# A four-layer graph network kernel: negated softmax arguments, and other orders of the recurrent steps and of the last pieces

## The diff under test

The softmax works on negated scores. The mask value becomes +1e30, the two columns `W @ a` are negated as they are copied to `w3x`, the leaky ReLU takes a minimum where it took a maximum, and the row minimum goes straight to the exponent as its bias, with scale -1. The separate negation of the row maximum goes. The step order, the EARLY tables and the four CLOSING lists get other orders of the same steps and pieces.

```diff
-MASKED = -1e30
+MASKED = 1e30
...
 STEP_ORDER = """
-1A0.0 1A1.0 1A3.0 1A2.0 1A4.0 2A0.0 1A5.0 2A1.0 2A0.1 1B2.0 2A2.0 2A1.1 3A0.0 2A2.1 1B1.0 1B0.0 1A7.0 3A0.1
-2B0.0 1B3.0 1A6.0 3A0.2 2B1.0 1B5.0 2B0.1 2A3.0 3A1.0 1B6.0 2B1.1 2A3.1 1B4.0 3A1.1 1B7.0 3A2.0 2B2.0 3B0.0
-3A2.1 4A0.0 3A1.2 3A2.2 2B2.1 4A0.1 3B0.1 2B3.0 4A1.0 4A0.2 4A1.1 2B3.1 3B0.2 3B1.0 4A1.2 4A0.3 4B0.0 3B2.0
-4A1.3 3B1.1 3B2.1 3B1.2 3B2.2 4B0.1 4B1.0 4B0.2 4B1.1 4B1.2 4B0.3 4B1.3
+1A1.0 1A0.0 1A6.0 1A2.0 1A3.0 2A0.0 1A4.0 1A5.0 2A0.1 2A1.0 2A2.0 1A7.0 2A1.1 1B2.0 2A3.0 2A2.1 3A0.0 2A3.1
+1B7.0 1B3.0 3A1.0 3A0.1 1B5.0 3A2.0 1B0.0 3A1.1 3A2.1 1B1.0 2B1.0 3A0.2 1B6.0 2B0.0 1B4.0 2B1.1 2B0.1 2B3.0
+3A1.2 3A2.2 3B0.0 2B2.0 2B3.1 4A1.0 2B2.1 3B0.1 3B1.0 4A1.1 3B2.0 4A0.0 4A1.2 4A0.1 3B1.1 3B0.2 4A0.2 4A1.3
+4A0.3 3B2.1 4B0.0 3B1.2 3B2.2 4B0.1 4B1.0 4B0.2 4B1.1 4B1.2 4B0.3 4B1.3
 """
...
-EARLY_PE = {(-9, 'end'): (('back', 0),), (-5, 'mid'): (('back', 1),), (-5, 'end'): (('l2_turn', 0),), (-4, 'end'):
-    (('neigh1', 0),), (-3, 'mid'): (('l2_turn', 1), ('back', 2),), (-1, 'end'): (('conv1', 0), ('neigh1', 1),
-    ('l2_turn', 2), ('conv1', 1),)}
+EARLY_PE = {(-8, 'end'): (('back', 0),), (-5, 'mid'): (('back', 1),), (-4, 'end'): (('l2_turn', 0), ('neigh1',
+    0),), (-2, 'mid'): (('l2_turn', 1), ('back', 2),), (-1, 'end'): (('conv1', 0), ('neigh1', 1), ('l2_turn',
+    2), ('conv1', 1),)}
...
 CLOSING_PE = pieces_of("""
...
-attend.12 neigh2.16 scores.14 conv2.16 l3_turn.15 turn_probs.13 values.15 attend.13 l3_turn.16 scores.15
+conv2.16 values.14 attend.12 l3_turn.15 scores.14 turn_probs.13 values.15 attend.13 l3_turn.16 scores.15
 values.16 turn_probs.14 scores.16 attend.14 turn_probs.15 attend.15 turn_probs.16 attend.16
...
 CLOSING_DVE = pieces_of("""
...
-inverse_sum.11 result.10 scores.13 inverse_sum.12 result.11 row_max.13 conv2.15 values.14 stats.15 result.12
-scores.14 conv2.16 stats.16 row_max.14 values.15 inverse_sum.13 result.13 scores.15 values.16 row_max.15
-scores.16 inverse_sum.14 row_max.16 result.14 inverse_sum.15 result.15 inverse_sum.16 result.16
+conv2.14 values.13 inverse_sum.11 inverse_sum.12 stats.14 scores.13 conv2.15 stats.15 result.11 row_max.13
+conv2.16 stats.16 values.14 result.12 scores.14 values.15 row_max.14 inverse_sum.13 scores.15 values.16
+row_max.15 inverse_sum.14 result.13 scores.16 inverse_sum.15 row_max.16 result.14 inverse_sum.16 result.15
+result.16
...
 CLOSING_POOL = pieces_of("""
-add_half.9 gather.12 add_half.10 l3_params.8 l2_params.11 l3_params.9 add_half.11 l2_params.12 gather.13
-gather.14 l3_params.10 l2_params.13 gather.15 add_half.12 l3_params.11 add_half.13 gather.16 l2_params.14
-add_half.14 l3_params.12 l2_params.15 add_half.15 l3_params.13 l2_params.16 l3_params.14 l3_params.15
-add_half.16 l3_params.16
+add_half.9 gather.12 l3_params.8 gather.13 l2_params.11 add_half.10 l3_params.9 gather.14 gather.15
+l2_params.12 l3_params.10 gather.16 add_half.11 l2_params.13 l2_params.14 add_half.12 add_half.13 l3_params.11
+l3_params.12 l2_params.15 add_half.14 add_half.15 l3_params.13 l2_params.16 add_half.16 l3_params.14
+l3_params.15 l3_params.16
 """)
...
                 for i in range(LATE_TILES[g]):
                     last = nc.scalar.activation(tile(late[:, L3_P, par, :], i), tile(late[:, L3_L, par, :], i), ACT.Exp,
-                                                bias=small[:, par, 1, i:i + 1], accum_out=small[:, par, 2, i:i + 1])
+                                                bias=small[:, par, 1, i:i + 1], scale=-1.0, accum_out=small[:, par, 2, i:i + 1])
...
-            nc.vector.tensor_copy(w3x[:, P:P + 2], PS[:, 5, 0:2]).then_inc(s("setup_ps"), 1)
+            nc.vector.tensor_scalar(w3x[:, P:P + 2], PS[:, 5, 0:2], -1.0, None, ALU.mult).then_inc(s("setup_ps"), 1)
...
                 nc.vector.scalar_tensor_tensor(late[:, L3_L, par, 0:width_of(g)], late[:, L3_Z, par, 0:width_of(g)], 0.2,
-                                               late[:, L3_Z, par, 0:width_of(g)], ALU.mult, ALU.max).then_inc(s("l3_l"), 1)
+                                               late[:, L3_Z, par, 0:width_of(g)], ALU.mult, ALU.min).then_inc(s("l3_l"), 1)
                 dve.wait_ge(s("l3_l"), g + 1)
-                nc.vector.tensor_reduce(small[:, par, 4, 0:LATE_TILES[g]], tiles(late[:, L3_L, par, 0:width_of(g)]), AX_X,
-                                        ALU.max).then_inc(s("l3_mx"), 1)
-                dve.wait_ge(s("l3_mx"), g + 1)
-                nc.vector.tensor_scalar(small[:, par, 1, 0:LATE_TILES[g]], small[:, par, 4, 0:LATE_TILES[g]], -1.0, None,
-                                        ALU.mult).then_inc(s("l3_m"), 1)
+                nc.vector.tensor_reduce(small[:, par, 1, 0:LATE_TILES[g]], tiles(late[:, L3_L, par, 0:width_of(g)]), AX_X,
+                                        ALU.min).then_inc(s("l3_m"), 1)
```

More of the change, by code:

```diff
@@ L124 @@
 LATE_POOL = ((3, "add_half"), (0, "gather"), (4, "l3_params"), (1, "l2_params"))
-EARLY_PE = {(-9, 'end'): (('back', 0),), (-5, 'mid'): (('back', 1),), (-5, 'end'): (('l2_turn', 0),), (-4, 'end'):
-    (('neigh1', 0),), (-3, 'mid'): (('l2_turn', 1), ('back', 2),), (-1, 'end'): (('conv1', 0), ('neigh1', 1),
-    ('l2_turn', 2), ('conv1', 1),)}
[L129 to L133, removed]
+EARLY_PE = {(-8, 'end'): (('back', 0),), (-5, 'mid'): (('back', 1),), (-4, 'end'): (('l2_turn', 0), ('neigh1',
+    0),), (-2, 'mid'): (('l2_turn', 1), ('back', 2),), (-1, 'end'): (('conv1', 0), ('neigh1', 1), ('l2_turn',
+    2), ('conv1', 1),)}
+EARLY_ACT = {(-6, 'end'): (('l2_norm', 0),), (-4, 'end'): (('l2_norm', 1), ('l2_ht', 0), ('neigh1', 0),), (-2,
+    'mid'): (('l2_ht', 1),), (-2, 'end'): (('l2_norm', 2),), (-1, 'mid'): (('conv1', 0),), (-1, 'end'):
+    (('neigh1', 1), ('l2_ht', 2), ('conv1', 1),)}
+EARLY_DVE = {(-8, 'end'): (('back', 0), ('stats_in', 0),), (-6, 'end'): (('back', 1),), (-5, 'mid'):
+    (('stats_in', 1),), (-3, 'end'): (('back', 2), ('stats_in', 2),)}
 EARLY_POOL = (("gather", 0), ("gather", 1), ("l2_params", 0), ("add_half", 0), ("gather", 2), ("l2_params", 1),
@@ L176 @@
 CLOSING_PE = pieces_of("""
[L177 to L182, removed]
-attend.12 neigh2.16 scores.14 conv2.16 l3_turn.15 turn_probs.13 values.15 attend.13 l3_turn.16 scores.15
+l2_turn.11 back.12 scores.8 neigh2.10 turn_probs.7 neigh1.11 back.13 conv2.10 l3_turn.9 conv1.11 values.9
+back.14 attend.7 l2_turn.12 neigh2.11 l3_turn.10 scores.9 neigh1.12 turn_probs.8 conv1.12 values.10 conv2.11
+l2_turn.13 scores.10 back.15 neigh2.12 neigh1.13 conv1.13 conv2.12 turn_probs.9 neigh2.13 l3_turn.11 attend.8
+l2_turn.14 values.11 conv2.13 scores.11 l3_turn.12 neigh1.14 turn_probs.10 conv1.14 attend.9 l2_turn.15
+back.16 values.12 attend.10 turn_probs.11 neigh2.14 scores.12 l3_turn.13 neigh1.15 conv2.14 values.13 conv1.15
+l2_turn.16 scores.13 neigh1.16 neigh2.15 conv1.16 conv2.15 attend.11 neigh2.16 l3_turn.14 turn_probs.12
+conv2.16 values.14 attend.12 l3_turn.15 scores.14 turn_probs.13 values.15 attend.13 l3_turn.16 scores.15
 values.16 turn_probs.14 scores.16 attend.14 turn_probs.15 attend.15 turn_probs.16 attend.16
@@ L186 @@
 CLOSING_ACT = pieces_of("""
[L187 to L191, removed]
@@ L192 @@
-probs_t.13 l3_norm.16 l3_ht.16 exponent.14 probs_t.14 exponent.15 probs_t.15 exponent.16 probs_t.16
+exponent.8 neigh1.11 l3_ht.9 l2_norm.12 conv1.11 l3_norm.10 l2_ht.12 l3_ht.10 neigh1.12 neigh2.11 probs_t.8
+l2_norm.13 conv1.12 l2_norm.14 l2_ht.13 exponent.9 neigh1.13 neigh2.12 conv1.13 l3_norm.11 probs_t.9 l3_ht.11
+neigh2.13 l3_norm.12 l2_ht.14 exponent.10 neigh1.14 l2_norm.15 l3_ht.12 probs_t.10 conv1.14 exponent.11
+l2_ht.15 l3_norm.13 probs_t.11 neigh2.14 neigh1.15 l2_norm.16 l3_ht.13 exponent.12 conv1.15 l2_ht.16 neigh1.16
@@ L193 @@
+neigh2.15 conv1.16 l3_norm.14 neigh2.16 l3_ht.14 probs_t.12 l3_norm.15 exponent.13 l3_ht.15 probs_t.13
+l3_norm.16 l3_ht.16 exponent.14 exponent.15 probs_t.14 probs_t.15 exponent.16 probs_t.16
 """)
 CLOSING_DVE = pieces_of("""
-values.8 back.12 stats_in.12 conv2.10 stats.10 values.9 inverse_sum.7 scores.8 row_max.8 back.13 stats_in.13
-result.7 scores.9 inverse_sum.8 conv2.11 stats.11 values.10 back.14 row_max.9 scores.10 stats_in.14 row_max.10
-conv2.12 result.8 inverse_sum.9 stats.12 values.11 scores.11 row_max.11 back.15 stats_in.15 conv2.13 stats.13
@@ L198 @@
-values.12 inverse_sum.10 result.9 back.16 scores.12 stats_in.16 row_max.12 conv2.14 stats.14 values.13
-inverse_sum.11 result.10 scores.13 inverse_sum.12 result.11 row_max.13 conv2.15 values.14 stats.15 result.12
-scores.14 conv2.16 stats.16 row_max.14 values.15 inverse_sum.13 result.13 scores.15 values.16 row_max.15
-scores.16 inverse_sum.14 row_max.16 result.14 inverse_sum.15 result.15 inverse_sum.16 result.16
+values.8 back.12 inverse_sum.7 scores.8 row_max.8 back.13 stats_in.12 conv2.10 stats.10 values.9 back.14
@@ new lines @@
+stats_in.13 scores.9 stats_in.14 values.10 row_max.9 conv2.11 stats.11 scores.10 result.7 row_max.10
```

(4 more changed lines are left out.)

## The program it belongs to

```python
h = relu(layernorm(x)); x = x + L0(h)     # graph convolution with two batch norms
h = relu(layernorm(x)); x = x + L1(h)     # two graph layers, then LSTMs over windows
h = relu(layernorm(x)); x = x + L2(h)     # two graph convolutions, (h_in + h_out) / 2
h = relu(layernorm(x)); x = x + L3(h)     # graph attention

# L1: windows of 1, 2, 3 and 4 tokens; each pass rewrites the last token of its windows
for p in range(1, 5):
    nw = T // p
    wins = h[:, :nw * p, :].reshape(B * nw, p, H)
    last = lstm_last(Wih[p - 1], Whh[p - 1], bih[p - 1], bhh[p - 1], wins)
    h = h.at[:, arange(nw) * p + (p - 1), :].set(last.reshape(B, nw, H))

# L3
Wh = h @ W
e = (Wh @ a1)[:, :, None] + (Wh @ a2)[:, None, :]
e = where(e >= 0, e, 0.2 * e)
e = where(adj == 0, -inf, e)
out = softmax(e, axis=-1) @ Wh
```

## Where the time went without the edit

| | before |
|---|---|
| median of 3 runs | 575.68 us |
| profiled execution: its own time / its span | 578.28 us / 576.5 us |
| TensorE matmul busy | 553.3 us, 96% |
| TensorE weight load busy | 433.6 us, 75% |
| VectorE busy | 469.6 us, 81% |
| ScalarE busy | 441.8 us, 77% |
| GpSimd busy | 163.6 us, 28% |
| mean granted TensorE clock | 0.995 |

### One profiled run, no edit

How to read it: one execution, slowest core, us unless ns; L and a number is a source line. 1 busy time by engine, 2 the same in 40 slices (tenths; PEclk the granted TensorE clock), 3 DMA queues, 4 the chain that set the end, 5 groups by cost and what they waited for, 6 DMA issues and landing times.

```text
span 576.5 us, 9655 instructions
## 1 busy us (share of the span) xinstructions
PE 553.3 (96%) x2927; PEld 433.6 (75%) x2927; DVE 469.6 (81%) x1339; ACT 441.8 (77%) x918; POOL 163.6 (28%) x268
## 2 busy tenths in 40 slices
PE   6999899999999999999999999999989999999995
PEld 5554344898887888888888889777667878787883
DVE  6997687899768999998878778787478989878885
ACT  4998894999878788879676675675669787878873
POOL 3442402233730000000000002231266656556430
PEclk9999999999999999999999999999999999999997
DMA  7300000120000000000000000000000000001011
GB/s 247 128 2 1 1 1 1 27 121 2 2 1 0 1 1 2 0 1 1 2 1 0 1 1 2 0 1 1 1 0 20 20 36 22 36 2 38 20 57 55
DMA packets 5666, 12.30 MB, mean 21 GB/s; under 512 B 752, under 2 KB 1392, under 8 KB 5488
## 3 DMA queue, kind: packets, MB, share of 16 engines
q1 hardware_dynamic: 4896, 10.49, 5.1%
q10 hardware_dynamic: 720, 1.20, 0.6%
HBM read 7.49 MB, written 4.19 MB: 20 GB/s over the span
## 4 chain that ended last, share of the span: by engine, by line
PE 51%; DVE 7%; ACT 6%; issue 3%; POOL 2%; DVEq 0%; ACTq 0%; POOLq 0%
PE PS L1250 18%; PE PS L1259 10%; PE PS L1016 7%; PE PS L1023 4%; PE PS L1215 2%; PE PS L1174 2%; PE PS L1191 2%; PE PS L1157 2%; PE PS L1159 2%; ACT gates L726 2%; ACT early L440 1%; DVE gates L994 1%; DVE cell L978 1%; PE PS L1201 1%; DVE cell L981 1%
## 5 line engine op out<-in xcount | busy, mean ns | idle before, releaser
L726 ACT ACTIVATE gates<-PS,gate_bias 128x512 f32<-128x512 f32 (+1 forms) x230 | 144.9, 672 | 30.3 <-PE PS L1259 21.3
L1250 PE MATMUL PS<-h_hi,w 128*128 128x512 f32 (+1 forms) x460 | 146.0, 385 | 1.9 <-ACT gates L726 1.1
L1250 PEld LDWEIGHTS PS<-h_hi,w 128*128 128x128 f32 x460 | 86.4, 188 | 19.9 <-issue 3.0
L1250 PE MATMUL PS<-h_lo,w 128*128 128x512 f32 (+1 forms) x230 | 88.1, 383 | 0.0
L1259 PE MATMUL PS<-s_hi,w 128*128 128x512 f32 (+1 forms) x256 | 82.1, 382 | 1.1 <-DVE s_lo L998 1.0
L567 POOL TENSOR_TENSOR early<-h_hi,h_lo 128x512 f32<-128x512 f32 (+1 forms) x17 | 21.8, 1292 | 192.5 <-DVE h_lo L998 192.5
L458 DVE BATCH_NORM_STATS2 tstats<-X 128x6 f32<-128x128 f32 x256 | 55.8, 279 | 5.5 <-DMA X<-in_x 4.5
L994 DVE TENSOR_TENSOR gates<-gates 128x512 f32<-128x512 f32 (+1 forms) x66 | 44.3, 672 | 16.3 <-ACT gates L741 15.6
L1259 PEld LDWEIGHTS PS<-s_hi,w 128*128 128x128 f32 x256 | 48.1, 188 | 9.6 <-DVE s_lo L998 2.0
L741 ACT ACTIVATE gates<-cell 128x512 f32<-128x512 f32 (+1 forms) x50 | 30.6, 611 | 32.1 <-DVE cell L981 32.0
L440 ACT ACTIVATE st<-X,norm 128x128 f32<-128x128 f32 x114 | 48.1, 507 | 6.1 <-POOL norm L504 6.0
(11 more groups left out here) (135 smaller groups left out, 1185.6 us busy)
## 6 DMA issues: line engine op xcount, KB each, us to landing
X<-in_x SPq DMA_DIRECT2D x16, 256.0 KB, 3.9
out<-X SPq DMA_DIRECT2D x15, 256.0 KB, 2.0
raw_w<-in_lstm SPq DMA_DIRECT2D x1, 2048.0 KB, 7.4
mats<-in_mats ACTq DMA_DIRECT2D x1, 640.0 KB, 8.9
out<-X SPq DMA_DIRECT2D x2, 128.0 KB, 1.7
graph<-in_graph ACTq DMA_DIRECT2D x1, 192.0 KB, 3.9
rows<-in_rows ACTq DMA_DIRECT2D x1, 192.0 KB, 7.8
mats<-in_mats ACTq DMA_DIRECT2D x1, 128.0 KB, 4.6
```

The costliest lines, as they stand in the source:

```text
L726: nc.scalar.activation(gates[:, n % 2, gate, 0:width(p)], bank(gate, n, p), func, bias=gate_bias[:, col:col + 1]).then_inc(s(name + "_done ...
L1250: last = mm(bank(gate, n, p), wt[:, p - 1, gate, :], windows((h_hi, h_lo)[part], p, j, half, u), start=k == 0, stop=k == 2 and j == 0)
```

## Timing with the edit

The kernel now needs 0.95% less time.

The changed kernel takes 571.14 us (median of 4 runs, 570.05 to 572.29), the kernel before beside it 575.99 us. The ratio is 0.9905, with a 95% interval of 0.9884 to 0.9926: 4.85 us less, outside the noise and inside the forecast range of 569.8 to 576.0 us. The profiled execution took 572.29 us, with a span of 570.5 us.

The account below looks back on a forecast made before the run. The prediction took TensorE as nearly full, with room only in 4.8 us and 7.8 us of idle time. Negation 0.3 + closing order 2.0 + step order 0.5 = 2.8 us, 575.7 to 572.9 us, range 569.8 to 576.0 us.

Parts of the forecast that it names:

- the place of one half-sum: Closing, GpSimd: add_half.16 ahead of l3_params.14 starts the last group's statistics up to 3.2 us earlier; counted at 2.0 us.
- 4.8 us of idle time in the recurrence: TensorE's idle time in the first stretch; the new step order may recover 0.5 us, limited by nine unchanged last steps.
- The forecast's way to the other side: Recurrence: dependent steps too close, TensorE waits some 5 us, closing gives back only 2 us: 579 us; slower had chance 0.09.
- "0.3 us" for the negation: Softmax: one 195 ns VectorE operation fewer in each of 17 groups, 3.3 us of VectorE; counted 0.3 us of time.
- TensorE nearly full: Last recurrence stretch and closing: TensorE busy 157.19 of 162.00 us, then 34.96 of 35.00, so no order wins much there.

## Looking back

### Why the prediction was right about the time, and wrong about its source

The forecast was 572.9 us and the measurement 571.14 us. The direction and the range held; the sum did not. Its largest term, 2.0 us for the place of one half-sum, is nearly nothing (at most about 0.5 us), and the largest real one, the EARLY tables, was not in it. That the total came near is luck: the other moves in the closing lists gave about what was booked for the half-sum. What the runs make of the 4.85 us, as shares of the time of the kernel before:

| part | this part alone in the kernel before | together with others |
|---|---|---|
| EARLY tables | 0.9945 | |
| CLOSING lists | 0.9957 | 0.9909 with the EARLY tables |
| negation | 1.0005 | 0.9873 with both, against 0.9909 without it |
| step order | 1.0026 | 0.9905 with all three, against 0.9873 without it |

**Main cause.** About half of the gain comes from the EARLY tables, which weave L2's first pieces into the last recurrent steps, and about half from the CLOSING lists of the last groups. With these two alone the kernel took 0.9909 of the time before, as much as the whole change gains. The other two parts roughly cancel: the negation, once these two are in, gives about 2 us, and the new step order costs 0.5 to 2 us.

**The new step order was to recover 0.5 us of 4.8 us of idle time in the recurrence.** The 4.8 us were read from a stretch that reaches 24 us past the last gate matmul: TensorE was idle for 2.2 us up to that matmul (407.8 us) and for 2.6 us behind it. The idle time in the recurrence was partly recovered, but by the wrong part. The forecast said that the last nine steps are the old ones, "which limits it". Yet the EARLY tables put their pieces into these very steps, and the sum had no term for them. In the old trace ScalarE spent 1.65 us on a norm of L2 (370.99 us) while TensorE waited 0.79 us, and then 0.36 us, for gate functions behind it. A second norm and a copy (384.79 us) stood ahead of a tanh that VectorE waited 2.08 us for; VectorE works its list in order, so the next step's state came late as well, and TensorE waited 1.00 us for that. With the new tables alone the recurrence, from its first gate matmul to its last, fell from 244.6 to 242.2 us, and the kernel took 0.9945 of the time before. The first place carries 2.2 of these 2.4 us. Moving ScalarE's pieces alone gave 0.9955.

The step order itself costs time: alone it took 1.0026 of before (1.0010 to 1.0042), and taking it out of the changed kernel gave 0.9873 where the changed kernel, measured beside other runs, has 0.9905. In both pairs of traces it makes the recurrence 0.6 us longer. The forecast's way to the other side, a step too close behind its predecessor, had this direction right; the 5 us of waiting it gave are not there.

**The half-sum of group 16, two places earlier on GpSimd, was counted at 2.0 us.** Moved alone in the old kernel it gave 1.0001, and put back in the changed one 0.9903 against 0.9905. The step that failed was reading a place in the chain as a price. conv2.16, VectorE's piece that adds the half-sum, waits for two inputs; the chain names the later one, which was 0.17 us behind TensorE's (559.84 against 559.67 us, the latter a modelled end). The trace puts 0.4 us on that wait in all.

The forecast was right that conv2.16 and the statistics behind it can come about 3 us earlier. With all the new closing lists alone conv2.16 starts 149.3 us behind the last gate matmul instead of 152.2 us, and with the half-sum moved alone 152.6 us. So the joint order of the four engines does it, and the closing lists give 0.9957 of the time, about 2.5 us. Which of their moves carries this was not tried.

The Trainium skill says that the queues of ScalarE, VectorE and GpSimd are strictly first in, first out (PSUM — Partial Sum Buffer, section Engine vs sequencer instructions). The traces agree: moved ahead in the old lists, the half-sum took its wait for ScalarE's norm of group 16 (548.74 us) with it and held up the parameters of group 14 until 550.40 us.

**"0.3 us" for the negation.** In the old lists it gives nothing (1.0005). In the new ones it gives more: with the new EARLY tables and CLOSING lists the kernel took 0.9909 of before (0.9892 to 0.9926), and with the negation added 0.9873 (0.9852 to 0.9894). The two were measured beside different runs of the kernel before, so the size of about 2 us is rough. The traces bear it out: with it VectorE's row minimum of group 16 comes 157.2 us after the last gate matmul, without it the row maximum comes after 158.8 us. Not all of that arises in the last two groups, for VectorE's conv2 of group 15 is already 0.8 us earlier. The 3.3 us of VectorE's work that the forecast took away was also mis-sized: it is 17 times the row's median of 195 ns, but the row adds up to 8.6 us, and with the negation alone VectorE's busy time fell by 8.0 us. That the negation counts only in the new lists fits VectorE's rows being the chain of the last groups there, as in the profile after; this reading is argued, not tested.

**TensorE nearly full, so that no order can win much.** This is right for the middle, from 432 to 530 us: 97.82 us busy of 98.00 before, 97.63 after. The whole change works in the last steps of the recurrence and in the last groups.

### What to carry to other kernels

With one in-order list for each engine, price a piece by what waits behind it in its own list: here fill-in work belonged behind the gate functions that the recurrence needs, and 1.65 us in the wrong place cost more than an operation in each of 17 groups did in the old lists. Being in the chain that ended last is no price: look at the second-latest input of the same piece, here 0.17 us away. A row's median is no sum: 17 times 195 ns is 3.3 us, and the row took 8.6 us. And test the parts of a bundle of orders apart: one of them, the step order, made this kernel slower, and the bundle hid it.

### What the runs showed of the hardware

TensorE's granted clock differs between executions of one kernel, and the time with it. Executions of the kernel before spanned 573.8 us with a mean clock of 0.999 and 576.4 us with 0.990; the changed kernel 568.3 us with 0.998 and 570.5 us with 0.991. The start differs too. In three of the eleven traces, that of the kernel before among them, eight matmuls at about 10 us took 2.08 us, in the other eight 1.16 us. The last groups show nearly the same two durations for eight matmuls at the lower and the higher level below, but at the start the profile gives no lower clock.

TensorE in the changed kernel's profile, where the clock fell after idle stretches:

```profile
559.57 0.66 PE L1021 MATMUL PS<-graph,late 128*128 128x128 f32 x4 [1.21 <-ACT late L695]
...
561.05 2.07 PE L1213 MATMUL PS<-wh,late 128*128 128x128 f32 x8 [0.60 <-ACT late L707]
...
564.43 1.19 PE L1213 MATMUL PS<-wh,late 128*128 128x128 f32 x4 [0.88 <-DVE X L951]
```

The same matmuls with the old step order, in an execution with a mean clock of 0.998:

```profile
560.23 1.16 PE L1213 MATMUL PS<-wh,late 128*128 128x128 f32 x8 [0.60 <-ACT late L707]
...
562.70 0.68 PE L1213 MATMUL PS<-wh,late 128*128 128x128 f32 x4 [1.09 <-DVE X L951]
```

The waits are nearly alike, the matmuls nearly twice as long. With the new step order alone the last stretch ran wholly at the lower level of 1.2 GHz:

```profile
550.00:568.00 18.00, 14.70 (x103) 12.56 (x104) 14.28 (x49) 11.48 (x37) 4.23 (x12) 0.97 0.16 60
568.00:578.30 10.30, 5.90 (x23) 4.43 (x21) 4.15 (x16) 2.88 (x11) 0.00 (x0) 0.50 0.14 51
```

The Trainium skill tells of a gate that halves the clock of TensorE's array according to how busy it has recently been (TensorE: Matmul & The Clock Gate, section What's actually happening). The rows agree in that the clock falls in the last groups, where TensorE waits more often (1.21 us at 559.57 us, and the clock was lower at 561.05 us); why one execution gets it earlier than another of the same kernel, no run here shows.

Executions with a mean clock of 0.997 or more can be compared by themselves:

| kernel | executions at 0.997 or more | us |
|---|---|---|
| before | 17 of 58 | 575.54 to 576.39 |
| half-sum moved alone | 4 of 12 | 575.77 to 576.14 |
| negation alone | 3 of 12 | 575.60 to 575.87 |
| step order alone | 1 of 12 | 575.99 |
| closing lists alone | 5 of 10 | 573.86 to 574.34 |
| EARLY tables alone | 5 of 8 | 572.50 to 573.18 |
| changed | 2 of 4 | 570.05 to 570.40 |
| changed, half-sum put back | 4 of 6 | 570.67 to 570.93 |
| changed, old step order | 5 of 5 | 569.39 to 569.73 |

The kernel with both the closing lists and the EARLY tables has no such execution. The order of the parts is the same here. The half-sum's place in the new lists is worth about 0.5 us. The step order costs 0.3 to 1.0 us in the changed kernel, which fits the 0.6 us of the recurrence. The rest of its 1.5 to 1.8 us goes with the clock: nine of twelve executions with the new step order alone had a mean clock of 0.990, and none of the five with the old order in the changed kernel was below 0.997. Whether the step order brings that about or chance did, the runs do not show.
